# Graph attention with residual and layer norm: probabilities transposed through DRAM and VectorE instead of TensorE

### Which function is being tuned?

```python
q = split_heads(x @ Wq + bq); k = split_heads(x @ Wk + bk); v = split_heads(x @ Wv + bv)
scores = einsum('bhqd,bhkd->bhqk', q, k) / sqrt(64) + beta * adj[:, None]
scores = where(adj[:, None] > 0, scores, -9e15)
out = einsum('bhqk,bhkd->bhqd', softmax(scores), v)      # heads joined again
return layernorm(x + out)                               # over the last axis
```

### What does the change do?

The probabilities are kept by block of 32 keys. In place of TensorE's transposes, SyncE writes those of a pair of heads (128 x 1024 float32, 512 KB) to DRAM in four transfers and reads them back in a fifth, with blocks in transposed places; VectorE then transposes inside blocks of 32 x 32 with one instruction. ScalarE rounds the upper pieces from that, and GpSimd makes the lower pieces, which VectorE made before. The factor 2^15 on the probabilities becomes a constant 3.99 added to the exponent's bias. The bank of the transposes becomes a second bank for attention. Some loads, the layer norm and the turns of x change places.

```diff
             def move_probs(i, hp):            # SyncE, new
+                wait_alone(sp, exp_ready, halves(i, hp, 1))
+                wait_alone(sp, p_loaded, i.count(PAIRS * 16, hp * 16))
+                for a in range(4):
+                    queries = slice(a * BLOCK, (a + 1) * BLOCK)
+                    sp.dma_start(p_moved[:, :, a, :].rearrange("j r n -> r j n"),
+                                 probs[queries, :, :, :, :].rearrange("p j h g b -> p j (h g b)"))\
+                      .then_inc(p_written, 16)
+                wait_alone(sp, p_is_turned, stages(i, hp) - 1)
+                wait_alone(sp, p_written, i.count(PAIRS * 64, hp * 64 + 64))
+                sp.dma_start(p_mixed.rearrange("p j h g b -> p (j h g b)"),
+                             p_moved.rearrange("j r a n -> (j r) (a n)")).then_inc(p_loaded, 16)
...
+            def stage(i, hp, first, last, far):          # SyncE
+                scored = stage_before(i, hp, 1, first)
+                if hp == PAIRS - 1 and not first:
+                    store_y(i.before())
+                if scored:
+                    move_probs(*scored)
+                if hp == 0 and not last:
+                    load_adj(i)
+                if hp == 4 and far and not last:
+                    load_next_x(i)
+                if hp == PAIRS - 1 and not last:
+                    load_y(i, first)
...
+            def pT_rest(i, hp, half):                    # GpSimd
+                pool.wait_ge(pT_rounded, halves(i, hp, half))
+                hi, lo = (part[:, half, :, :].rearrange("p g (j b) -> p j g b", b=BLOCK) for part in (pT_hi, pT_lo))
+                pool.tensor_tensor(lo, p_turned[:, :, half, :, :], hi, ALU.subtract).then_inc(pT_split, 1)
...
                 if summed:                               # TensorE
-                    transpose_probs(*summed, 0)
                 project(i, hp, 0, first)
-                if summed:
-                    attend(*summed, 0, spread=hp == 2 and not last)
-                    transpose_probs(*summed, 1)
                 if scored:
                     scores(*scored)
                 project(i, hp, 1, first)
                 if summed:
+                    attend(*summed, 0, spread=hp == 2 and not last)
                     attend(*summed, 1)
...
             def exps(i, hp, half):                       # ScalarE
                 act.wait_ge(negmax_ready, halves(i, hp, half))
+                act.activation(lifted[:, half * GB:(half + 1) * GB], negmax[:, half * GB:(half + 1) * GB], ACT.Identity,
+                               bias=lift[:, 0:1]).then_inc(max_lifted, 1)
...
+            def turn_probs(i, hp):                       # VectorE
+                dve.wait_ge(p_loaded, i.count(PAIRS * 16, hp * 16 + 16))
+                since(dve, pT_split, halves(i, hp, 0) - 1)
+                dve.transpose(p_turned.rearrange("p j h g b -> p (j h g b)"),
+                              p_mixed.rearrange("p j h g b -> p (j h g b)")).then_inc(p_is_turned, 1)
...
+                if summed:                               # VectorE, in stage
+                    turn_probs(*summed)
                 qk_out(i, hp, 0)
+                if scored:
+                    mask_scores(*scored, 0)
+                    mask_scores(*scored, 1)
...
+                qk_out(i, hp, 1)
                 if summed:
                     attn_out(*summed, 0, spread=hp == 2 and not last)
-                if scored:
-                    mask_scores(*scored, 0)
-                if summed:
-                    pT_lo_of(*summed, 1)
-                if scored:
-                    mask_scores(*scored, 1)
-                qk_out(i, hp, 1)
-                if summed:
                     attn_out(*summed, 1)
```

More of the change, by code:

```diff
@@ L68, in resnorm_attention @@
     HIGHEST = 3e38
-    P_SCALE = 2.0 ** 15
+    P_LIFT = 3.99
     EXPONENT = 0x7F800000
@@ L76, in resnorm_attention @@
     V_TILES = [[(0, 0), (1, 0)], [(2, 0)], [(3, 0)], [(0, 1)], [(1, 1)], [(2, 1), (3, 1)]]
-    X_TURNS = [[], [], [0, 1], [2, 3], [4, 5], []]
-    X_CHUNKS = [[], [], [], [0, 1], [2, 3], [4, 5]]
+    X_TURNS = [[], [], [0, 1, 2], [3, 4], [5], []]
+    X_CHUNKS = [[], [], [], [0, 1, 2], [3, 4], [5]]
+    LN_GRAPHS = [[0], [1, 2], [3]]
     V_AT, Q_AT, K_AT = {}, [], []
@@ L99, in halves, with stages @@
         return i.count(HALVES, 2 * hp + half + 1)
+    def stages(i, hp):
+        return i.count(PAIRS, hp + 1)
     def qk_of(i, hp, is_k):
@@ L151, in resnorm_attention @@
         pT_lo = in_piece(0, 512, 512, F16, "p (h g n) -> p h g n", h=2, g=GB)
-        probs = in_piece(0, 1024, 1024, F32, "p (h g n) -> p h g n", h=2, g=GB)
+        probs = in_piece(0, 1024, 1024, F32, "p (j h g b) -> p j h g b", j=4, h=2, g=GB)
+        p_mixed = in_piece(0, 2048, 1024, F32, "p (j h g b) -> p j h g b", j=4, h=2, g=GB)
+        p_turned = in_piece(0, 3072, 1024, F32, "p (j h g b) -> p j h g b", j=4, h=2, g=GB)
+        p_moved = nc.dram_tensor("p_moved", [4, BLOCK, 4, 2 * GB * BLOCK], F32, kind="Internal").ap()
         y_odd = within(C, 4, F32, "p (g d) -> p g d", g=GB)
@@ L184, in resnorm_attention @@
         negmax = sb("negmax", [P, 2 * GB])
+        lifted = sb("lifted", [P, 2 * GB])
+        lift = sb("lift", [P, 1])
         rinv = sb("rinv", [P, 2, GB])
@@ L227, in resnorm_attention @@
         score_ps = [bank("score_ps0"), bank("score_ps1")]
-        pT_ps = bank("pT_ps")
-        attn_ps = bank("attn_ps")
+        attn_ps = [bank("attn_ps0"), bank("attn_ps1")]
         ALL_AT = 512 - P
@@ L260, in resnorm_attention @@
         negmax_ready = sem("negmax_ready")
+        max_lifted = sem("max_lifted")
         exp_ready = sem("exp_ready")
-        pT_ready = sem("pT_ready")
+        p_written = sem("p_written")
+        p_loaded = sem("p_loaded")
+        p_is_turned = sem("p_is_turned")
         pT_rounded = sem("pT_rounded")
@@ L371, in load_y, with move_probs @@
                 sp.dma_start(y[1 - i.parity], x_g[i.next().index()]).then_inc(y_loaded, 16)
-            def group(i, first=False, last=False, far=True):
[L374 to L381, removed]
+            def move_probs(i, hp):
+                wait_alone(sp, exp_ready, halves(i, hp, 1))
[21 more added lines that the diff above has]
+                    load_y(i, first)
+            def group(i, first=False, last=False, far=True):
+                for hp in range(PAIRS):
+                    stage(i, hp, first, last, far)
             for g in range(GB):
@@ L401, in _ @@
             group(END, last=True)
+            move_probs(END, PAIRS - 1)
             for part in range(2):
@@ L432, in group @@
                     summed = stage_before(i, hp, 2, first)
+                    if 1 <= hp < 3:
+                        fill_y(i, range(2 * hp - 2, 2 * hp))
                     if summed:
-                        add_to_y(*summed, 0)
+                        for half in range(2):
+                            pT_rest(*summed, half)
                     qk_rest(i, hp, 0)
@@ L437, in group @@
                     if summed:
-                        add_to_y(*summed, 1)
-                    if hp < 2:
-                        fill_y(i, range(2 * hp, 2 * hp + 2))
+                        for half in range(2):
+                            add_to_y(*summed, half)
             pool.memset(ident[:, :], 0.0).then_inc(ident_zeroed, 1)
@@ L453, in _ @@
             pool.memset(eps[:, :], EPS)
+            pool.memset(lift[:, :], P_LIFT)
             pool.memset(x_max[:, GB:GB + 1], SMALLEST)
@@ L460, in _ @@
             for hp in (PAIRS - 2, PAIRS - 1):
+                for half in range(2):
+                    pT_rest(END, hp, half)
                 for half in range(2):
@@ L519, in transpose_x @@
                 done.then_inc(proj_ready, 1)
[L521 to L526, removed]
             def spread_x(i):
                 pe.wait_ge(x_step, i.count(X_STEPS, 7))
-                pe.matmul(attn_ps[:, ALL_AT:], ones_b[:, :], diag[:, 0, :], start=True, stop=True)\
+                pe.matmul(attn_ps[0][:, ALL_AT:], ones_b[:, :], diag[:, 0, :], start=True, stop=True)\
                   .then_inc(x_spread, 1)
@@ L535, in attend @@
                 pe.wait_ge(pT_split, halves(i, hp, half))
-                since(pe, attn_scaled, halves(i, hp, half) - 1)
+                since(pe, attn_scaled, halves(i, hp, half) - 2)
                 if hp % (PAIRS // 2) == 0 and half == 0:
@@ L542, in attend @@
                 for g in range(GB):
-                    to = attn_ps[:, g * VS:g * VS + HD + 1]
+                    to = attn_ps[half][:, g * VS:g * VS + HD + 1]
                     p_hi, p_lo = pT_hi[:, half, g, :], pT_lo[:, half, g, :]
@@ L560, in stage @@
                     pe.wait_ge(w_step, OTHERS_SCALED - 3)
-                    pe.matmul(attn_ps[:, :2 * P], ones_b[:, :], diag[:, 0:2, :].rearrange("p a b -> p (a b)"),
+                    pe.matmul(attn_ps[0][:, :2 * P], ones_b[:, :], diag[:, 0:2, :].rearrange("p a b -> p (a b)"),
```

(85 more changed lines are left out.)

### What does the profiler show before the change?

The page is one execution under the profiler, slowest core; times in us unless marked ns, Lnnn a source line. Parts: engine busy times, 40 slices in busy tenths (PEclk is TensorE's granted clock), DMA queues, the critical chain, the costliest instruction groups (busy, mean ns, idle before and its releaser), DMA issues.

```text
span 2794.7 us, 62634 instructions
## 1 busy us (share of the span) xinstructions
PE 2739.2 (98%) x22331; PEld 1571.5 (56%) x22331; DVE 2116.6 (76%) x6655; ACT 1274.9 (46%) x2869; POOL 985.1 (35%) x911
## 2 busy tenths in 40 slices
PE   5999999999999999999999999999999999999997
PEld 2555555555555555555555555555555555555554
DVE  7777777777777777777777777777777777777765
ACT  2544444444444444444444444444444444444434
POOL 1333333333333333333333333333333333333332
PEclk7999999999999999999999999999999999999998
DMA  6211222202222112222022221122221122220211
GB/s 182 49 32 43 73 73 73 56 24 67 73 73 73 37 37 72 73 73 69 25 54 73 73 73 44 30 73 72 73 69 32 46 73 73 73 47 27 73 47 46
DMA packets 444930, 170.83 MB, mean 61 GB/s; under 512 B 384928, under 2 KB 410528, under 8 KB 444640
## 3 DMA queue, kind: packets, MB, share of 16 engines
q1 hardware_dynamic: 444464, 166.48, 23.8%
q0 software_dynamic: 176, 0.40, 0.1%
HBM read 116.53 MB, written 50.33 MB: 60 GB/s over the span
## 4 chain that ended last, share of the span: by engine, by line
PE 97%; DVE 2%; ACT 0%; issue 0%; DMA 0%; POOL 0%; SPq 0%; POOLq 0%; DVEq 0%; ACTq 0%
PE proj_ps L477 18%; PE proj_ps L478 18%; PE proj_ps L479 18%; PE proj_ps L496 9%; PE proj_ps L495 9%; PE proj_ps L497 9%; PE pT_ps L525 6%; PE score_ps L510 5%; PE attn_ps L545 2%; PE attn_ps L547 2%; PE attn_ps L546 2%; DVE w_max L722 0%; DVE w_lo L727 0%; DMA x_in<-in_x_dram 0%; DVE v_max L722 0%
## 5 line engine op out<-in xcount | busy, mean ns | idle before, releaser
L654 ACT ACTIVATE w_raw<-w_raw,negmax 128x128 f32<-128x128 f32 x1536 | 490.5, 390 | 261.0 <-DVE negmax L927 256.9
L660 ACT ACTIVATE w_raw<-pT_ps 128x512 f16<-128x512 f32 x384 | 228.9, 596 | 671.1 <-PE pT_ps L525 671.1
L419 POOL TENSOR_TENSOR k_lo<-qk,k_hi 128x512 f16<-128x512 f32 x192 | 246.2, 1282 | 722.4 <-ACT k_hi L621 722.4
L927 DVE CUSTOM_DVE_ANT_0 w_raw<-score_ps,mask,s_back 128x128 f32<-128x128 f32 x1536 | 445.9, 347 | 36.9 <-PE score_ps L510 33.8
L477 PE MATMUL proj_ps<-xT_even,w_hi 128*128 128x512 f16 x1152 | 439.1, 381 | 6.3 <-DVE w_lo L727 6.3
L478 PE MATMUL proj_ps<-xT_even,w_hi 128*128 128x512 f16 x1152 | 438.0, 380 | 0.0
L479 PE MATMUL proj_ps<-xT_even,w_lo 128*128 128x512 f16 x1152 | 437.8, 380 | 0.0
L477 PE MATMUL proj_ps<-w_raw,w_hi 128*128 128x512 f16 x1152 | 437.6, 380 | 0.0
L478 PE MATMUL proj_ps<-w_raw,w_hi 128*128 128x512 f16 x1152 | 436.6, 379 | 0.0
L479 PE MATMUL proj_ps<-w_raw,w_lo 128*128 128x512 f16 x1152 | 436.6, 379 | 0.0
L910 DVE SCALAR_TENSOR_TENSOR v_lo<-proj_ps,v_hi 128x384 f16<-128x384 f32 x256 | 142.7, 558 | 295.7 <-ACT v_hi L628 295.1
(11 more groups left out here) (119 smaller groups left out, 5484.0 us busy)
## 6 DMA issues: line engine op xcount, KB each, us to landing
x_in<-in_x_dram SPq DMA_DIRECT2D x128, 384.0 KB, 6.8
y_even<-in_x_dram SPq DMA_DIRECT2D x16, 1536.0 KB, 8.2
w_raw<-in_x_dram SPq DMA_DIRECT2D x16, 1536.0 KB, 9.0
out_dram<-y_even SPq DMA_DIRECT2D x16, 1536.0 KB, 6.0
out_dram<-w_raw SPq DMA_DIRECT2D x15, 1536.0 KB, 6.0
adj_in<-in_adj_dram SPq DMA_DIRECT2D x32, 256.0 KB, 2.8
w_raw<-in_L_gnn_Wv_dram SPq DMA_DIRECT2D x6, 384.0 KB, 9.6
w_raw<-in_L_gnn_Wq_dram SPq DMA_DIRECT2D x6, 384.0 KB, 7.7
```

What stands on the lines that cost most here:

```text
L419: pool.tensor_tensor(lo[:, hp % 2, :], qk32[:, is_k, :], hi[:, hp % 2, :], ALU.subtract).then_inc(qk_ready, 1)
L654: done = act.activation(probs[:, half, g, :], probs[:, half, g, :], ACT.Exp, bias=negmax[:, at:at + 1], scale=-1.0)
L660: act.activation(pT_hi[:, half, :, :], pT_ps[:, :].rearrange("p (g n) -> p g n", n=N), ACT.Copy, scale=P_SCALE).then_inc(pT_rounded, 1)
L927: done = dve.tensor_tensor_reduce(probs[:, half, g, :], score_ps[half][:, rows], mask[:, i.parity, g, :], s_back[:, i.parity:i.parity + 1] ...
```

### How long did it take before?

| what | us |
|---|---|
| profiled execution, own time / span | 2796.52 / 2794.7 |
| TensorE busy | 2739.2 (98%) |
| VectorE busy | 2116.6 (76%) |
| ScalarE busy | 1274.9 (46%) |
| GpSimd busy | 985.1 (35%) |
| the 16 DMA engines on the large transfers | 23.8% of the span |
| chain of work that ended last | TensorE 97% |
| one exponential, 128 x 128 (L654), mean | 0.390 |
| query or key copy out of PSUM (L902), mean | 0.81 |
| GpSimd's lower piece of keys, 128 x 512 (L419), mean | 1.28 |
| issuing the four transfers of the next x (L353), 1053.0 to 1064.0 | 10.97 |
| TensorE busy from 1000 to 1086 | 86.00 of 86.00 |
| granted TensorE clock from 1000 to 1086 | 1.00 |

### What did the forecast say?

TensorE bounded the kernel before; after the change a 14.2 us loop was to set the pace: 85 us a group plus 5 for the queue, 32 x 90 + 74 + about 10 = 2964 us. Predicted: 2950 us, range 2690 to 3110.

### What happened to the run time?

The kernel now needs 3.6% more time.

The changed kernel takes 2897.19 us (median of 4 runs, 2894.86 to 2899.78) against 2796.78 before: 1.036 times as long, 95% interval 1.0342 to 1.0377.

The account below looks back on a forecast made before the run.

Parts of the forecast that it names:

- The loop: Once a stage, VectorE's turn, masks, exponentials, move and next turn: 14.2 us, above a one-tile stage, setting the pace.
- Ahead of the move: Part from the turn's start to the exponentials' end: turn 1.4, masks 3.4, query copy 0.8, lift and four exponentials 1.6; 7.2 us.
- The eight masks: VectorE's masks of the next pair, between turn and exponentials: 8 x (0.347 + 0.084) = 3.4 us.
- only four exponentials: ScalarE's work behind the last maximum: the lift and four exponentials, about 1.6 us.
- The move: Probabilities through DRAM: two 512 KB transfers one after the other, about 3.4 us each, 7 with four issues.
- The queue: In stage 5 the next x and the 1536 KB store stand ahead of the move: about 5 us a group.
- The sum: Whole kernel: 32 groups of 90 us, plus 74 and about 10, make 2964 us.
- start and end: Time outside the 32 groups: 74 us as before, plus about 10 for the exposed last moves.
- the last moves: Moves left exposed, added to the time for start and end: about 10 us.
- The other side: Transfers land in 5 us together, queue costs nothing, TensorE keeps the pace: 2628 us; chance of faster 0.29.
- the 79.5: Time of a group in us with the transposes removed from TensorE and all else hidden.
- a stage's transposes: Both halves' transposes on TensorE's path, removed by the change: 2 x 0.47 us a stage.

### Why was the prediction right, and where its sizes were off?

**The main cause.** The change took the transposes off TensorE and put a round trip through DRAM into a loop that is run once a stage: VectorE turns a pair's probabilities, then masks the next pair's scores, ScalarE takes their exponentials, SyncE moves them, and only then can VectorE turn them. With the move left out and all engine work kept, the kernel took 2653 us, with TensorE busy 97% of the span: everything in the change but the move is worth 144 us against 2797. With the move kept and nearly all other traffic cut away it took 2810 us, so the move alone takes the whole gain back; with the other traffic as well it is 2897. Per group, from turn to turn, that is 80.6, 85.1 and 88.2 us. Making the move one read longer added 3.12 us to each of 192 stages on the mean, which shows that the loop with the move in it, and not TensorE, sets the pace. It doesn't do so everywhere: with little other traffic TensorE still holds 43% of the chain, and in 43 of the changed kernel's 192 turns VectorE did not stand waiting for the move. TensorE's clock is not the cause: its mean granted share is 0.978 in the changed kernel and 0.993 without the move, but TensorE holds only 8% of the changed kernel's chain.

**The loop, forecast at 14.2 us a stage: right in kind, slightly too long, with errors that offset each other.** Measured are medians of 13.3 to 14.7 us from turn to turn in five stages of six. Ahead of the move, 7.2 us were forecast from the turn's start to the end of the exponentials, and 6.2 are measured in most stages. The eight masks were put at 3.4 us by adding the mask's 0.347 and the reading of its maximum, 0.084; on VectorE's timeline one follows the other every 0.27 us, 2.2 in all, since they overlap. Against that, only four exponentials were counted behind the masks. In fact the chain leaves VectorE after the first four masks and then holds two lifts and all eight exponentials, 3.1 us. In one of the intervals read, from 1035.75, ScalarE's upper pieces and its rounding of the query, which the forecast left out, reach the exponentials at the same time as the masks. Two more things were not foreseen. In one stage of a group ScalarE loads an activation table, 1.28 us, ahead of its exponentials, and the interval there is 14.5. And in one stage VectorE's own list, with the layer norm and the next x, is as long as the loop: 13.5 us, mostly without a wait for the move.

**The move, forecast at 7 us from two transfers of other sizes (256 KB in 2.7 us, 1536 KB in 6.0): right in the total, with parts that offset each other.** The median is 7.0 us from the first issue to the landing. In the interval read closely it was 7.24: 4.0 for the four writes with their issuing, 3.1 for the read, and a wait between them. The forecast had nearly all of it in two landings of 3.4 us; the landings take 2.3 and 3.2 us, and issuing four writes takes 1.75 more. The Trainium skill, "DMA: Bandwidth & Descriptors", section "Anatomy of one DMA — SWDGE (gpsimd) path", fits one DMA by about 2.0 us and the bytes over 436 GB/s. By that the estimate is 2.3 us for 128 KB and 3.2 for 512 KB; the trace has medians of 2.3 and 3.2, for transfers that SyncE issued, so it agrees for these beyond the path that the page fits. It doesn't agree for the 384 KB pieces of the next x: by the same fit the estimate is 2.9 us, and the median is 5.9.

**The queue, forecast at 5 us a group: right in its place, too large in its effect.** From the turn of stage 5 to the next one the interval is 19.0 us (median), since the issuing of the next x and the store stand ahead of the move. Cutting that traffic did take 4.3 us out of this interval, but the one behind it grew by 1.0, and the kernel gained only 87 us, 2.7 a group. Two stages with two value tiles lie next to the long interval, and TensorE needs about 15 us in each, so a part of the delay would have been there without it; that is a reading of the chain and was not tested by itself. With the x transfers spread over three stages the interval fell to 15.0 us, but VectorE then waited 9.95 us for the last of them and the kernel took 3047 us.

**The sum.** 90 us a group were forecast and 88.2 are measured. The 85 of it that the loop alone was to take are the 85.1 measured with little other traffic, but this agreement is partly luck: TensorE holds 43% of that chain. The queue's 5 are 3.1 by the difference of the two means, 2.7 by the kernels' times. For start and end 84 were forecast, 74 as before and 10 for the last moves; 2897 less 32 x 88.2 leaves 75, so the 10 do not show. The sum of the forecast's own terms is 2964 us, 67 too long: 58 in the groups and 9 at the ends. The time said, 2950, is 14 below that sum, and no reason is given for it.

**The other side, 2628 us if the move hid: its condition wasn't met.** It wanted both transfers to land in 5 us together and the queue to cost nothing. They land in 5.5 us, and the issuing of the writes adds 1.75. Without the move the kernel took 2653 us, 25 above that sum: a group took 80.6 us where 79.5 were forecast, and the ends 10 less than the 84. A small slip stands in the 79.5: a stage's transposes were taken as 2 x 0.47 us, and the second four take 0.44 (as at 1012.07 in the chain of the kernel before).

**What misled.** TensorE's largest wait is put down to GpSimd's lower pieces (180 us ahead of attention). With half of that work left out, so that a piece took 681 instead of 1159 ns, the time fell by 10 us, and VectorE waited 426 us for the move instead of 306. GpSimd only ends TensorE's wait; the chain, with 1% for GpSimd and 43% for transfers and their issuing, was the view to trust.

### What carries over to other kernels?

When work is moved off the engine that sets the pace, look for the loop that the new path closes: follow one item through the in-order lists until it meets the next item's work, and compare the sum of the latencies round it with the stage that remains. Here the stage of TensorE fell from 14.2 to 13.4 us on the mean and the loop took 13.3 to 14.7, of which the move, two dependent transfers and their issuing, took about half. A queue that carries a transfer on such a loop should hold nothing long ahead of it, and a load that is moved later to make room must still land before the first in-order instruction that waits for it.

### What did the runs show of the hardware?

- Four times the bytes did not take SyncE's transfers twice as long: 128 KB landed in 2.3 us and 512 KB in 3.2 (medians). The 384 KB pieces of the next x, issued four in a row, took 5.9.
- Issuing four transfers of 128 KB took 1.75 us on a quiet queue and 4.7 behind the next x and the store.
- VectorE's reading of an accumulated maximum (84 ns) overlaps the next instruction: mask follows mask every 0.27 us although one lasts 0.346.
- One load of an activation table by ScalarE took 1.28 us, and where it lay in the loop the interval from turn to turn was 14.5 us (median) where others were 13.3 to 13.5.
- The granted clock fell where TensorE waited, and stayed lower just behind that: in the changed kernel it was 1.00 from 1000 to 1014, 0.96 from 1014 to 1028, where TensorE was busy 11.15 of 14 us, and 0.92 from 1028 to 1042, so that a part of that stretch ran at the lower of the two levels (1.2 instead of 2.4 GHz). Over the execution it was 0.978, against 0.99 before and 0.913 where the probabilities were read twice.
